# GpSimd's normalised tiles by add and multiply from minus the mean, with every chain of work placed anew

**Profile.** One profiled execution on the slowest core, in us unless ns is written; L12 is line 12 of the kernel. 1 busy time (PEld: TensorE's weight loads), 2 busy tenths in 40 slices (PEclk: granted clock), 3 DMA queues, 4 the chain that ended last, 5 costly groups with the idle time before them and its releaser, 6 DMA issues.

```text
span 738.5 us, 8314 instructions
## 1 busy us (share of the span) xinstructions
PE 625.0 (85%) x2948; PEld 332.7 (45%) x2948; DVE 659.3 (89%) x470; ACT 591.9 (80%) x993; POOL 333.1 (45%) x187
## 2 busy tenths in 40 slices
PE   8865999899887999899959869988638999698856
PEld 5731444555242575545415546544114563245525
DVE  2547989998999999999999969799989999999994
ACT  1266889997688989999879938999997979984770
POOL 1131162298900098971059964384991071060010
PEclk9988999999898999999989979999888999899979
DMA  8431774533576060534853240161525070806001
GB/s 287 168 113 62 231 262 144 194 120 128 187 210 218 14 243 1 190 123 176 253 193 121 98 159 1 55 231 48 209 89 194 3 256 1 285 0 229 28 1 57
DMA packets 40026, 103.07 MB, mean 140 GB/s; under 512 B 4081, under 2 KB 13041, under 8 KB 39985
## 3 DMA queue, kind: packets, MB, share of 16 engines
q1 hardware_dynamic: 39184, 100.18, 38.8%
q10 hardware_dynamic: 800, 2.37, 1.5%
HBM read 23.08 MB, written 4.19 MB: 37 GB/s over the span
## 4 chain that ended last, share of the span: by engine, by line
PE 35%; ACT 23%; POOL 15%; DVE 13%; issue 11%; DMA 2%; ACTq 0%; POOLq 0%; SPq 0%; DVEq 0%
ACT G L1273 10%; DVE G L1481 10%; POOL X L1015 8%; PE Y L1659 7%; PE MB L1687 5%; PE MB L1532 4%; PE MB L1595 3%; PE MB L1637 3%; PE MB L1614 3%; PE MB L1626 3%; ACT XN L1070 2%; POOL XN L1002 2%; ACT L1155 2%; PE MB L1683 1%; ACT XI L1173 1%
## 5 line engine op out<-in xcount | busy, mean ns | idle before, releaser
L1481 DVE TENSOR_TENSOR_SCAN G<-G,RV 128x1024 f32<-128x1024 f32 (+3 forms) x256 | 535.8, 2157 | 20.6 <-ACT G L1273 19.3
L1273 ACT ACTIVATE G<-RD,COL 128x1024 f32<-128x1024 f32 (+1 forms) x288 | 279.3, 1042 | 26.5 <-PE Y L1659 24.4
L1659 PE MATMUL Y<-G,RW 128*32 128x512 f32 x1024 | 133.8, 638 | 40.5 <-DVE G L1481 39.0
L963 POOL TENSOR_TENSOR LV<-LV,HALF 128x4 f32<-128x4 f32 (+1 forms) x25 | 44.1, 1764 | 111.5 <-DVE LV L1331 58.1
L1015 POOL TENSOR_SCALAR X<-X,LV 128x256 f32<-128x256 f32 x32 | 86.9, 2725 | 0.8
L1659 PEld LDWEIGHTS Y<-G,RW 128*32 128x32 f32 x1024 | 27.1, 113 | 115.6 <-DVE G L1481 59.3
L1002 POOL TENSOR_SCALAR XN<-X,LV 128x256 f32<-128x256 f32 x24 | 78.4, 3271 | 1.3
L1614 PE MATMUL MB<-XT,WI 128*128 128x512 f32 x128 | 65.7, 643 | 7.3 <-ACT XT L1097 7.3
L976 POOL TENSOR_SCALAR LV<-LV 128x4 f32<-128x4 f32 x18 | 15.2, 845 | 119.1 <-ACT X L1151 42.9
L1687 PE MATMUL MB<-WO,ZS 128*128 128x256 f32 x256 | 64.2, 387 | 0.9 <-DVE ZS L1490 0.9
L1626 PE MATMUL MB<-XI,DIAG 128*64 128x512 f32 x248 | 58.8, 610 | 4.9 <-DMA XI<-XI 4.9
(11 more groups left out here) (110 smaller groups left out, 803.6 us busy)
## 6 DMA issues: line engine op xcount, KB each, us to landing
RD<-DW SPq DMA_DIRECT2D x60, 512.0 KB, 3.8
RV<-DW SPq DMA_DIRECT2D x60, 512.0 KB, 5.2
W<-in_w SPq DMA_DIRECT2D x48, 256.5 KB, 4.1
XI<-XI SPq DMA_DIRECT2D x22, 256.5 KB, 5.3
X<-in_x SPq DMA_DIRECT2D x8, 512.0 KB, 5.5
out<-X SPq DMA_DIRECT2D x7, 512.0 KB, 3.0
G<-in_w SPq DMA_DIRECT2D x4, 513.0 KB, 8.7
ZS<-in_w SPq DMA_DIRECT2D x4, 513.0 KB, 12.2
```

Source lines behind the costliest of these rows:

```text
L1273: eng.activation(G[:, i % NG, 1 + t0:1 + t1], RD[:, q, t0:t1], ACT.Exp, scale=NAC[:, states(i):states(i) + 1]).then_inc(sems["exp"])
L1481: eng.tensor_tensor_scan(g[:, at:1 + t1], g[:, at:1 + t1], v[:, at:1 + t1], first, ALU.mult, ALU.add).then_inc(sems["scan"])
L1659: ins = eng.matmul(Y[32 * q:32 * q + 32, 512 * h:512 * h + 512], RW[:, states(i + o), :], G[:, (i + o) % NG, 512 * h + 1:512 * h + 513], s ...
```

**Old kernel.**

- time, median of 3 runs: 747.5 us (744.62 to 750.36)
- the profiled execution, its time and span: 740.3 us, 738.5 us
- mean granted TensorE clock: 0.942
- PE busy: 625.0 us (85%)
- DVE busy: 659.3 us (89%), of it scans 535.8 + 38.7 us
- ACT busy: 591.9 us (80%), of it exponentials 279.3 us
- POOL busy: 333.1 us (45%)
- chain that ended last, by engine: PE 35%, ACT 23%, POOL 15%, DVE 13%, issue 11%

**Computes.**

```python
x = x + 0.5 * ffn(layernorm(x))
x = x + ssm(layernorm(x))
x = x + 0.5 * ffn(layernorm(x))

def layernorm(x):                      # eps = 1e-5
    return (x - mean(x)) / sqrt(var(x) + eps)

def ffn(x):                            # 8 groups of 512 tokens; W1 (8, 1024, 256), W2 (8, 256, 1024)
    h1 = einsum("gmh,goh->gmo", x.reshape(8, 512, 256), W1) + b1[:, None, :]
    return (einsum("gmo,gho->gmh", h1, W2) + b2[:, None, :]).reshape(x.shape)

def ssm(x):                            # 256 -> 512 channels, 16 states each
    x_in, z = split(x @ Wi.T + bi)
    u = silu(causal_depthwise_conv(x_in, 4 taps) + conv_b)
    dt = softplus(x_in[..., :32] @ Wdt.T + bdt)
    h[t] = h[t-1] * exp(-dt[t] * exp(A_log)) + dt[t] * Bm * u[t]
    y[t] = sum over states of h[t] * Cm
    return (y * silu(z)) @ Wo.T + bo + x * Dv.mean()
```

**Change tried.** The column `lv[:, 4, :]` now holds minus the mean, so that `norm` on GpSimd, and `vnorm` on VectorE for the blocks that aren't gauged, add it and multiply by the reciprocal deviation, in place of subtracting the mean and multiplying. The product of mean and deviation (`mr`) changes its sign with it, and so does the factor of the skip column. Beside that the constants of the schedule are new: where each chain is opened, the order of the pieces in the head, the rests before the shifted copy is sent (`SHD`), the steps whose shifted copy is issued by SyncE's queue and not by ScalarE's (`SYNCED`), and block 19's row sum is made by VectorE and not by ScalarE (`VSUM`).

```diff
--- before.py
+++ after.py
@@ -53,7 +53,7 @@
         "xtc": (0, 25), "ms": (0, 35), "mtc": (0, 25), "ffn": (0, 30), "op": (0, 30), "xi": (0, 52), "xd": (0, 17), "u": (0, 30),
         "z": (0, 30), "softset": (0, 57), "dt": (0, 62), "silu": (0, 57), "expset": (0, 57), "unset": (0, 57),
         "save": (0, 10), "carry": (0, 5)}
-RATE, STORE = 640, 80
+RATE, STORE = 1040, 80
 FIRST = ["dts", "proj", "outs"]
 
 
@@ -61,28 +61,28 @@
 UNITS = [(k, p, s) for k in range(16) for p in range(2 if k in SPLIT else 1) for s in range(16)]
 AT = {unit: i for i, unit in enumerate(UNITS)}
 
-PLAN = {"outs": ((1, 6), (5, 2), (10, 7)), "back0": ((3, 12), (5, 0), (5, 1)),
-        "back1": ((2, 12), (10, 15), (13, 14)), "x0": ((0, 3), (4, 2), (7, 6)), "first0": ((0, 8),),
-        "front0": ((0, 10), (0, 14), (8, 1)), "x1": ((0, 7), (2, 15), (5, 12)), "first1": ((0, 4),),
-        "front1": ((0, 9), (4, 7), (8, 8)), "ln0": ((1, 6), (4, 1), (6, 3)), "ln1": ((1, 6), (6, 2), (6, 1)),
-        "merge0": ((2, 0), (6, 13)), "merge1": ((0, 0), (1, 15)), "dts1": ((0, 0),), "proj1": ((0, 7),),
-        "cents": ((2, 8),), "skips": ((2, 7), (7, 9), (8, 9))}
-
-DTS, PROJ = (-21, -20, -20, -20), (-25, -52, -31, -27)
-
-SENDS, LATE = (11, 11, 14, 15), (11, 11, 11, 14)
-REPD, REPL = 9, 8
-HREST = 3, 1, 3
+PLAN = {"outs": ((0, 14), (4, 5), (10, 8)), "back0": ((3, 13), (6, 1), (4, 6)),
+        "back1": ((3, 9), (10, 11), (13, 15)), "x0": ((0, 2), (4, 2), (7, 3)), "first0": ((0, 8),),
+        "front0": ((0, 11), (0, 0), (7, 12)), "x1": ((0, 0), (2, 2), (3, 11)), "first1": ((0, 1),),
+        "front1": ((0, 9), (4, 7), (8, 8)), "ln0": ((1, 1), (4, 5), (4, 15)), "ln1": ((1, 11), (6, 2), (7, 3)),
+        "merge0": ((1, 15), (6, 13)), "merge1": ((0, 2), (2, 12)), "dts1": ((0, 0),), "proj1": ((0, 7),),
+        "cents": ((2, 8),), "skips": ((2, 6), (7, 11), (6, 10))}
+
+DTS, PROJ = (-21, -20, -20, -21), (-31, -33, -32, -27)
+
+SENDS, LATE = (11, 11, 13, 15), (11, 11, 12, 14)
+REPD, REPL = 9, 11
+HREST = 5, 0, 1
 WARM = 3
 REST = 4
 SHIFT = 2
 WAIT = 6
 LAG = 1
-GAP = 2
-HEAD = "sllbsssbslllcbslbcbllblbblbsllbccsalsabslsslsbslbsbslbll"
-SHD = (3, 0, 6, 2, 2, 1, 3, 2, 3, 0, 5, 3, 4, 3, 7, 1)
-VSUM, VXI, VXT = (6, 7, 13), ((0, 1), (1, 0), (1, 1)), ()
-SYNCED = (2, 3, 4, 6, 7, 8, 10, 11, 12, 13, 14)
+GAP = 1
+HEAD = "slbllcbssssslllblcblscbblbslllclbbsasablsslbssbsbbslsllsslss"
+SHD = (1, 0, 6, 4, 2, 2, 8, 4, 4, 2, 11, 3, 1, 6, 4, 2)
+VSUM, VXI, VXT = (6, 7, 13, 19), ((0, 1), (1, 0), (1, 1)), ()
+SYNCED = (3, 4, 5, 6, 7, 8, 9, 10, 11, 13, 15)
 
 
 def passes(k):
@@ -973,7 +973,7 @@
                     if c >= 6:
                         for part in normed(c - 6):
                             e.wait_ge(part, c - 6)
-                    eng.tensor_scalar(lv[:, 4, :], lv[:, 0, :], 1.0 / 256, 0.0, ALU.mult, ALU.add).then_inc(sems["mean"])
+                    eng.tensor_scalar(lv[:, 4, :], lv[:, 0, :], -1.0 / 256, 0.0, ALU.mult, ALU.add).then_inc(sems["mean"])
                 elif stage == "mr":
                     c, = a
                     lv = tokens(c)[4]
@@ -999,8 +999,8 @@
                     e.wait_ge("rstd", c)
                     e.wait_ge("mean", c)
                     for i in (2, 3):
-                        ins = eng.tensor_scalar(xn[:, i, :], v[:, i, :], mean(c, i), lv[:, 3, i:i + 1],
-                                                ALU.subtract, ALU.mult)
+                        ins = eng.tensor_scalar(xn[:, i, :], v[:, i, :], lv[:, 4, i:i + 1], lv[:, 3, i:i + 1],
+                                                ALU.add, ALU.mult)
                     ins.then_inc(sems["norm"])
                 elif stage == "skip":
                     c, i = a
@@ -1010,7 +1010,7 @@
                     e.wait_ge(*free(c))
                     if i == 0:
                         eng.tensor_scalar(lv[:, 5, :], lv[:, 3, :], DM[:, 0:1], 1.0, ALU.mult, ALU.add)
-                        eng.tensor_scalar(lv[:, 6, :], lv[:, 2, :], DM[:, 0:1], -1.0, ALU.mult, ALU.mult).then_inc(sems["skips"])
+                        eng.tensor_scalar(lv[:, 6, :], lv[:, 2, :], DM[:, 0:1], -1.0 if gauged(c) else 1.0, ALU.mult, ALU.mult).then_inc(sems["skips"])
                         eng.wait_ge(sems["skips"], (count.value["skip", a] + 3) // 4)
                     eng.tensor_scalar(v[:, i, :], v[:, i, :], lv[:, 5, i:i + 1], lv[:, 6, i:i + 1],
                                       ALU.mult, ALU.add).then_inc(sems["skip"])
@@ -1374,7 +1374,7 @@
                         e.wait_ge("mean", c)
                     for i in range(4 if early(c) else 2)[tiles(pr)]:
                         ins = eng.tensor_scalar(xn[:, i, :], v[:, i, :], mean(c, i), lv[:, 3, i:i + 1],
-                                                ALU.subtract, ALU.mult)
+                                                ALU.subtract if gauged(c) else ALU.add, ALU.mult)
                     ins.then_inc(sems["vnorm"])
                 elif stage == "vxi":
                     k, hf = a
```

**Effect.** Change in run time: -1.3%.

The changed kernel took 736.7 us, median of 4 runs (736.2 to 740.46), against 747.6 (744.62 to 750.36). The ratio is 0.9866 with a 95% interval of 0.9817 to 0.9916: about 1.3% faster, 10.8 us by the medians.

The account below looks back on a forecast made before the run. VectorE, busy 659.3 of 738.5 us, was taken to bound the kernel, so only its idle 79 us could fall. The terms -2 - 9 - 2 + 1.2 + 3 = -8.8 us took 747.5 to 738.7; predicted 739 us, range 727 to 751.

Parts of the forecast that it names:

- faster by over 1%: Whole kernel: faster by over 1% had chance 0.52, within 1% 0.37, slower by over 1% 0.11.
- Bound by VectorE, and what may fall is its idle time: Whole kernel: VectorE is busy 659.3 of 738.5 us, mostly unchanged scans, so only its idle 79 us can fall.
- The arithmetic saves 16 us of GpSimd's work, most of it hidden, 2 us on the path: GpSimd's 24 normalised tiles: each falls from 1218 to 548 ns, 16 us less work, mostly hidden; 2 us gained.
- The long durations: GpSimd's tiles: cases up to 7524 ns, skip tiles at 6747, show it held up by something other than its arithmetic.
- VectorE takes no more time for its own half either way: VectorE's half of the normalised tiles: takes no more time with either arithmetic.
- RATE does nothing: The constant RATE: no effect, since with either value the line ends at STORE after every scan.
- The placement halves the scans' waits for exponentials, 9 us: Scans' waits for exponentials, 19.3 us in total: the new placement shortens them by perhaps half, 9 us.
- 2 us in the head: The head, where half of VectorE's time is idle: the new placement shortens it by 2 us.
- 1.2 us for block 19's sum on VectorE: Block 19's row sum: moving it onto VectorE costs about 1.2 us, estimated from three such sums, 3.6 us in all.
- The way to the slower side: Chains opened elsewhere put other work before exponentials on ScalarE and TensorE; scans' waits grow 9.7 us: 757 us.

**Why the prediction was right, and where it was wrong.**

The forecast was 739 us in 727 to 751 with "faster by over 1%" as the likeliest case; the time was 736.7 us, ratio 0.9866 (0.9817 to 0.9916). The total held, but its terms did not, so that the total came out by luck: the sum gave 2 us to the arithmetic and 11 us to the new placement, while in the runs the arithmetic alone gave 5.1 us by the medians (ratio 0.9886), the placement alone took 6.5 us more (ratio 1.0036, with 1 in its interval), and the two together gave 10.3. The parts don't add up to the whole: the arithmetic was worth 5.1 us in the old placement and 16.8 in the new one, by the medians.

**What made the gain.** The main cause is the arithmetic of GpSimd's normalised tiles, where they stand ahead of work that TensorE waits for. With the arithmetic alone the kernel took 740.6 us against 745.7 for the kernel before; with the placement alone, 752.2. With both it took 735.4, and each of these runs (733 to 739) was shorter than any with the placement alone (742 to 755). The new placement with the new arithmetic in block 18 and in blocks 12, 13, 5 and 4 only, five of the twelve that GpSimd shares, took 736.0 us; with the old arithmetic in block 18 and the new in all others the whole gain was gone, 745.6 us against 745.5 for the kernel before.

**Bound by VectorE, and what may fall is its idle time: right.** VectorE is busy 659.3 us before and after, its scans 535.8 and 535.6 us.

**"The arithmetic saves 16 us of GpSimd's work, most of it hidden, 2 us on the path": the main step that failed.** The least durations were read rightly: 1218 ns fell to 549, the 552 ns of a second trace alike. The work saved was larger than 24 x 0.67 = 16 us: the tiles took 78.4 us before and 48.6 after, 29.8 us less. The share of GpSimd's busy time, 45% over the span, said nothing of the stretches where its work is one unbroken row with a consumer at the end. In step 8 that row is the two tiles of block 18, four skip tiles and the merged weights. It took 28.5 us with the old arithmetic and 21.0 with the new, in the same placement, and the longest wait of a scan behind it fell from 11.5 to 2.6 us:

| two tiles of block 18, four skip tiles, two merged weights | old arithmetic | new arithmetic |
|---|---|---|
| GpSimd L1002, two tiles | 10.50 us | 4.23 us |
| GpSimd L1012, L1013, skip columns | 0.5 us | 5.7 us |
| GpSimd L1015, four skip tiles | 16.48 us | 6.19 us |
| GpSimd L1021, merged weights | 0.94 us | 4.85 us |
| TensorE at the transposes, waiting for them | 10.4 us | 3.5 us |
| a scan, waiting for its exponential | 11.5 us | 2.6 us |

**Why 1.3 us of arithmetic became 7.5.** The long durations had been put down, in the forecast, to something other than the arithmetic, and rightly: tiles whose least is 1218 ns took up to 7524. But it was concluded that a cheaper tile would then save little. The opposite holds. In the table above the skip tiles and the weights have the same arithmetic in both columns, and still the four skip tiles take 16.48 or 6.19 us. A tile on GpSimd has its least duration where no scan is running as it begins, and is otherwise drawn out by one to three scans of 2.28 us: in the trace of the kernel before, the 17 normalised and skip tiles within 6% of their least all began with no scan running, and the 33 that took over 2.2 us all had scans beside them. A shorter tile more often ends before the next scan: the second tile of blocks 12 and 18 fell from 4.74 us to 2.63 and 0.57. And work behind it comes sooner: with the new arithmetic GpSimd reached its skip tiles at 417.5 us, ahead of VectorE's row sum of 1.2 us, and began three of the four, 0.56 us each, before the first of seven scans in a row; with the old it reached them at 421.8 us, with the first of these scans, and one tile took 6.85 us. So the 7.5 us are in good part a gap of VectorE's that was met or missed, which holds for this row in this order and is no fixed price of a tile. The Trainium skill, "SBUF — State Buffer", section "Who interferes with whom", says that a VectorE instruction with two SBUF inputs contends with a GpSimd instruction that reads SBUF; a scan has two such inputs, and the durations here agree with that as far as GpSimd is concerned. The scans lost little: 22 of the 224 scans of 1024 tokens before, and 24 after, took 2.40 to 2.54 us where the median is 2.27, each of them begun while an instruction of GpSimd was running, and the scans take 535.8 us in all before and 535.6 after. That the contention is for a port was not tried by itself.

TensorE's granted clock is not the cause of its wait of 10.4 us: it was 1.00 (2.4 GHz) as the wait began at 428.9 us, and fell to 0.50 (1.2 GHz) at 434 us, after 5 us of TensorE's idle time.

**"VectorE takes no more time for its own half either way": right.** Its tiles of these blocks took 462 ns before and 467 after.

**"RATE does nothing": right** by the line of code that uses it; both values give the same order of all 1874 pieces of work.

**"The placement halves the scans' waits for exponentials, 9 us": wrong.** Their total fell by 1.2 us, 19.3 to 18.1, in the first pair of traces. With the old arithmetic the new placement cost 6.5 us by the medians, and there they totalled 26.7 us. With the old placement and the new arithmetic they totalled 12.1 us, the least of all. With the new arithmetic the placement gave 5.2 us by the medians, 740.6 to 735.4, but the given ratios, 0.9886 and 0.9861, differ by far less than their intervals, so it isn't shown that it gives anything. Where the 5.2 us would lie the traces don't show: the spans of the two profiled runs, 732.4 and 732.1 us, are the same. The runs of the kernel with the arithmetic alone reach from 731 to 743 us and those of the change from 733 to 739, so it may be that the new placement mends only its worse runs. That is left open.

**"2 us in the head": wrong.** With the head and the first iteration's chains placed as before, the changed kernel took 733.5 us against 735.4, no loss. VectorE was busy 37.2 us of the first 74, and 38.1 before. A reading of the first pair of traces alone would have misled further: by step 5 the changed kernel was 10 us behind, then 12 us were won back in steps 5 to 9. In a second pair of traces with the old and new head both were at 277 us. Those 10 us were between single runs.

**"1.2 us for block 19's sum on VectorE": right.** Four such sums took 4.8 us, before three took 3.6.

**The way to the slower side** (the new openings put side work ahead of exponentials, 757 us) was near what the placement did by itself, 752.2 us; by its mechanism, in step 8 where the longest wait lies, it was another thing, since what stood in front was GpSimd's row and not ScalarE's or TensorE's own work.

**The two queues share one wait.** The kernel before shows 11.6 us outside scans in step 8 and 3.5 in step 6 in one trace, 5.9 and 7.6 in another, and 207.7 and 208.6 us for steps 4 to 8 in both. All traces with the old arithmetic in either queue have 207 to 212 us for these steps, all with the new in both have 199 to 202. With the last merged weights made by VectorE in the kernel before, and no change of arithmetic, step 8 took 4.9 us, but so it nearly did in the second trace of the unchanged kernel (5.9). The median was 736.7 us against 750.1 and the given ratio 0.9968 (0.9913 to 1.0024), so whether that is a gain stays open.

**What to carry to other kernels.**

Judge an engine that is 45% busy by its unbroken rows of work and by what stands at the end of each: a few microseconds there reach the bound engine through another engine's in-order queue. Where short instructions of GpSimd run beside long ones of VectorE, a saving is not the difference of their least durations; here it was several times that (7.5 us for 1.3). So read the same row of instructions in two traces from its first start to its last end. And before a difference between two traces is explained, look at a second trace of each kernel: here 10 us at step 5 were nothing but two runs.

**What the runs showed of the hardware that was not expected.**

- A 128x256 tile with a subtract first takes 1218 ns at the least on GpSimd and one with an add first 549 ns, as multiply and add does (546). On VectorE the two forms took 462 and 467 ns.
- GpSimd's instructions fall on a few durations while scans run, and they repeat: 10.50, 16.48 and 0.94 us for one row in two kernels of 744.0 and 741.3 us span that differ in eleven other blocks, and 4.23 us for its two normalised tiles in two others, of 732.1 and 742.2 us span.
- A row sum of VectorE (L1342, one tile read) did not hold GpSimd up: a skip tile inside its 1.21 us took 0.56 us, its least. Beside the scans that followed (two tiles read each) skip tiles of the same size took 4.56 to 6.85 us.
- TensorE at 1.00 of its clock stood idle for 10.4 us, and its granted clock was 0.50 from 434 to 444 us, for the last 5 us of the idle time and the first 4.7 us of the work after it.
- An instruction of 128x4 elements (L1013) took 0.26 us in one of these rows and 3.34 us in another: next to a scan the size of a small instruction says nothing.
